# Sorting the first layer's tokens by expert, and one list of steps that every engine follows

**Profiler page.** One profiled execution on the slowest core, in us unless ns is written; L12 is line 12 of the kernel. 1 busy time (PEld: TensorE's weight loads), 2 busy tenths in 40 slices (PEclk: granted clock), 3 DMA queues, 4 the chain that ended last, 5 costly groups with the idle time before them and its releaser, 6 DMA issues.

```text
span 982.3 us, 17378 instructions
## 1 busy us (share of the span) xinstructions
PE 802.7 (82%) x5756; PEld 514.7 (52%) x5756; DVE 519.5 (53%) x1301; ACT 421.3 (43%) x746; POOL 442.7 (45%) x415
## 2 busy tenths in 40 slices
PE   5688899999999899999999999664645577579880
PEld 2234356566565465665655666443434455457660
DVE  3643655766767567668577544324232526235444
ACT  1322253863846637647558343123223433235440
POOL 3211236456465455564556545201651436555450
PEclk9658779999999899999999999755555757889995
DMA  7211999980000000000000000000153202326527
GB/s 273 96 48 61 199 156 157 157 120 2 2 2 1 3 1 2 1 2 1 2 1 2 2 1 0 1 0 6 39 81 49 58 25 59 87 76 104 95 60 256
DMA packets 64599, 56.15 MB, mean 57 GB/s; under 512 B 5605, under 2 KB 57832, under 8 KB 64128
## 3 DMA queue, kind: packets, MB, share of 16 engines
q1 hardware_dynamic: 59120, 43.78, 25.2%
q0 software_dynamic: 4960, 10.56, 3.1%
q10 hardware_dynamic: 432, 0.68, 0.2%
HBM read 26.81 MB, written 28.65 MB: 56 GB/s over the span
## 4 chain that ended last, share of the span: by engine, by line
PE 65%; issue 11%; DVE 9%; ACT 6%; DMA 4%; POOL 2%; another core or an unknown queue 2%; ACTq 0%; POOLq 0%; DVEq 0%; SPq 0%
PE bank L1437 11%; PE bank L1424 6%; PE bank L1426 5%; PE bank L1425 5%; PE bank L1348 5%; PE bank L1586 3%; PE bank L1357 3%; PE bank L1370 3%; PE bank L1499 2%; DMA results<-work,rowbuf 2%; PE bank L1430 2%; PE bank L1521 1%; PE bank L1520 1%; PE bank L1324 1%
## 5 line engine op out<-in xcount | busy, mean ns | idle before, releaser
L569 POOL TENSOR_TENSOR work<-work 128x512 f32<-128x512 f32 x128 | 163.3, 1280 | 140.9 <-DVE work L984 128.3
L1437 PE MATMUL bank<-work,W 128*128 128x512 f32 x256 | 138.9, 625 | 6.0 <-ACT ob L759 4.8
L746 ACT ACTIVATE work<-bank 128x512 f32<-128x512 f32 x128 | 76.6, 598 | 152.5 <-PE bank L1426 151.1
L984 DVE TENSOR_TENSOR work<-work,bank 128x512 f32<-128x512 f32 x128 | 87.2, 685 | 90.4 <-ACT work L746 90.1
L1424 PE MATMUL bank<-xh,Wh 128*128 128x512 f32 x256 | 130.1, 508 | 3.6 <-issue 3.6
L551 POOL TENSOR_TENSOR Sx<-Sx,srec 128x1024 f32<-128x1024 f32 x32 | 61.5, 1923 | 116.6 <-DVE srec L917 113.6
L661 POOL DMA_INDIRECT results<-work,rowbuf x71 | 69.2, 975 | 83.2 <-DVE work L1222 53.2
L1426 PE MATMUL bank<-xh,Wl 128*128 128x512 f32 x256 | 101.2, 395 | 0.0
L1425 PE MATMUL bank<-xl,Wh 128*128 128x512 f32 x256 | 100.9, 394 | 0.0
L1586 PE MATMUL bank<-W,work 128*128 x284 | 54.3, 320 | 33.1 <-ACT work L845 12.9
L640 POOL DMA_INDIRECT region<-rows,where x64 | 62.8, 981 | 39.9 <-issue 32.6
(11 more groups left out here) (246 smaller groups left out, 1547.6 us busy)
## 6 DMA issues: line engine op xcount, KB each, us to landing
region<-pad SPq DMA_DIRECT2D x16, 1040.0 KB, 22.4
work<-w1gv_dram SPq DMA_DIRECT2D x8, 640.0 KB, 4.2
rowbuf<-region SPq DMA_DIRECT2D x71, 65.0 KB
work<-b_dram SPq DMA_DIRECT2D x71, 64.0 KB
rows<-results SPq DMA_DIRECT2D x8, 512.0 KB, 5.3
work<-w_dram POOLq DMA_DIRECT2D x8, 256.0 KB, 4.0
W<-w_dram SPq DMA_DIRECT2D x2, 1024.0 KB, 7.5
out_dram<-X SPq DMA_DIRECT2D x8, 256.0 KB, 6.1
```

What stands on the lines that cost most here:

```text
L569: pool.tensor_tensor(h2[:, u % 4, :], h[:, u % 2, :], csb[:, (u // FT) % 2, :], ALU.mult)\
L746: act.activation(silu[:, u % 2, :], G(u), ACT.Silu).then_inc(g_read, 1)
L984: nc.vector.tensor_tensor(h[:, u % 2, :], silu[:, u % 2, :], U(u), ALU.mult).then_inc(h_sb, 1)
L1437: mm(bank[:, ACC, :], W2[0][:, u, :], h2[:, u % 4, :], start=(u == 0), stop=(u == UNITS - 1))\
```

**Old kernel.**

- time, median of 3 runs: 976.48 us (973.4 to 985.58)
- profiled execution, its own time: 984.16 us
- its span: 982.3 us
- TensorE busy: 802.7 us (82%)
- VectorE busy: 519.5 us (53%)
- GpSimd busy: 442.7 us (45%)
- ScalarE busy: 421.3 us (43%)
- dense experts, up: lines 1424, 1425, 1426: 130.1, 100.9, 101.2 us (256 matmuls each)
- dense experts, down: line 1437: 138.9 us (256 matmuls)
- sparse tiles, up: lines 1577, 1578, 1579: 38.2, 31.1, 30.8 us (71 matmuls each)
- scatter of rows to the table, line 640: 62.8 us (64 on GpSimd)
- scatter of results, line 661: 69.2 us (71 on GpSimd)
- the dense experts run: from about 80 to about 625 us
- covariance and Newton end: at about 648 us
- the last 22.3 us (960 to 982.3): fetch, sum and store, TensorE idle

**Computes.**

```python
x = x + attention(layernorm(x))                 # windows of 64 tokens, 16 heads of 8 channels
t = layernorm(x)
combine = top2(softmax(t @ router_w)), the two weights scaled to sum 1, zero elsewhere   # T x 8
h = silu(einsum('td,edf->tef', t, w1)) * einsum('td,edf->tef', t, w3) * combine[:, :, None]
x = x + einsum('tef,efd->td', h, w2)            # 8 experts, 128 -> 256 -> 128
x = x + whiten(layernorm(x)) * gamma + beta     # covariance over all tokens, 4 groups of 32, 3 Newton steps
t = layernorm(x)
gates = top2(softmax(t @ router_w + router_b))  # not rescaled
h = t @ w1[e] + b1[e]
y = (silu(h @ wg[e] + bg[e]) * (h @ wv[e] + bv[e])) @ w2[e] + b2[e]
x = x + sum over e of gates[e] * y[e]
```

**Patch.** The first layer's experts are sparse too. Its rows are sorted through a second DRAM table and go through 71 tiles as in the second layer; ScalarE instead of VectorE takes the down product out of PSUM there, since this layer has no output bias. The first table isn't filled with padding beforehand: after the last scatter, eight more scatters put 128 padding rows behind each expert's last row. The loop over spans gives way to one list of named steps (attention, routing, scatters, expert tiles, weight preparation), sorted by step number, that every engine walks in the same order. Each step that uses a PSUM bank has a fill number on that bank, with a full and a free semaphore per bank. The covariance runs after the first layer's results are fetched; its transposed, normalized rows are kept in SBUF (in the place of the first layer's weights) and the whitening reads them there. The order in which the sync engine issues its transfers is new as well.

```diff
+ATT_STEP = {"a_stats": 0, "a_y": 1, "T": 2, "Q": 3, "K": 4, "V": 5, "S0": 6, "S1": 7, "E0": 7, "S2": 8, "E1": 8,
+            "T0": 9, "O0": 10, "S3": 10, "E2": 10, "T1": 11, "E3": 11, "O1": 12, "T2": 13, "O2": 15, "T3": 16,
+            "O3": 17, "J": 17}
+PERIOD = 16
+NO_TILE = range(7, 12)
+PREP_STEP = {"stats1": 18, "rows": 19, "turn": 21, "logits": 22, "route": 23, "gates": 24, "place": 25, "list": 26}
+PUT_STEP = 25
+SPLIT_STEP = tuple(2 * e + 1 for e in range(E))
+FOLD_STEP = tuple(19 + 4 * e for e in range(E))
+GROUP_STEP = tuple(4 * PERIOD * g // 2 + 52 for g in range(len(MOE_GROUPS)))
+LAST_ATT = PERIOD * (BLOCKS - 1) + 12
+COV_STEP = {"sum0": 0, "c_stats": 0, "yc": 1, "yturn": 1, "mean": 1, "cov": 2}
...
+def tile_steps(layer, at):
+    for t in range(TILES_MOE):
+        T = layer * TILES_MOE + t
+        if t % 2 == 0:
+            yield at[t] - 1, "xt", layer * PAIRS_MOE + t // 2
+        yield at[t], "up", T
+        yield at[t] + 1, "ht", T
+        yield at[t] + 2, "dn", T
+        yield at[t] + 2, "out", T
...
+def in_order(steps):
+    return [(name, i) for _, _, i, name in sorted((s, ORDER.index(name), i, name) for s, name, i in steps)]
...
+LAYER0, MIDDLE, LAYER1 = in_order(first_layer()), in_order(between()), in_order(second_layer())
+ATT_BANKS, COV_BANKS, WHITE_BANKS = (4, 6), (4, 5, 6, 7), (5, 6)
...
         @block.sync
...
-            for e in range(E):
-                if e >= RAW_SLOTS:
-                    sp.wait_ge(fold_ps, e - RAW_SLOTS + 1)
-                sp.dma_start(raw1[:, e % RAW_SLOTS, :], w1gv[e]).then_inc(w1gv_slot[e % RAW_SLOTS], 16)
...
+            sp.dma_start(raw1, w1gv[0]).then_inc(ld_raw1, 16)
+            sp.dma_start(W2[0][:, :, :], w2_0).then_inc(ld_w2[0], 16)
+            sp.dma_start(W2[1][:, :, :], w2_1).then_inc(ld_w2[1], 16)
+            for e in range(2, E):
+                sp.wait_ge(w0l, e - 1)
+                sp.dma_start(raw0[:, e % 2, :], w13[:, e, :, :].rearrange("p a f -> p (a f)"))\
+                    .then_inc(w13_slot[e % 2], 16)
             sp.wait_ge(pad_sb, 2)
+            sp.dma_start(region[0][E * REGION:, :], pad[:, :]).then_inc(region_set[0], 16)
             for f in range(FILLS):
                 n = min(FILL, REGION_ROWS // P - f * FILL)
-                rows_f = region[f * P * FILL:f * P * FILL + P * n, :]
+                rows_f = region[1][f * P * FILL:f * P * FILL + P * n, :]
                 sp.dma_start(rows_f.rearrange("(p r) n -> p r n", p=P), pad[:, :].unsqueeze(1).to_broadcast([P, n, ROW]))\
-                    .then_inc(region_set, 16)
-            sp_sparse(sp)
+                    .then_inc(region_set[1], 16)
+            for e in range(1, E):
+                wait_full(sp, "fold", e - 1)
+                sp.dma_start(raw1, w1gv[e]).then_inc(ld_raw1, 16)
+            sp_tiles(sp, 0)
+            sp_fetch(sp, 0)
+            sp_tiles(sp, 1)
+            sp_fetch(sp, 1)
...
+        def dve_fold(e):
...
+            dve.wait_ge(ld_raw1, 16 * (e + 1))
+            w1 = raw1[:, 0:FF].rearrange("p (t d) -> p t d", t=FT)
+            v.tensor_reduce(w1_mean[:, 0, :], w1, AXIS_X, ALU.add).then_inc(w1_ready, 1)
...
+        def pool_put(U, j):
...
+            if j == 0:
+                pool.wait_ge(twin_sb, 2 * U + 2)
+                pool.wait_ge(place_sb, U + 1)
+                pool.wait_ge(gates_sb, 2 * U + 2)
+                pool.wait_ge(where_sb, U + 1)
+                if layer:
+                    pool.wait_ge(region_set[1], 16 * FILLS)
+            for k in range(2):
+                at = where[:, U % 2, 2 * j + k:2 * j + k + 1]
+                pool.indirect_dma_start(region[layer], bass.IndirectOffsetOnAxis(ap=at, axis=0),
+                                        unit_rows(U)[:, j, k, :], None, bounds_check=REGION_ROWS - 1, oob_is_err=False)\
+                    .then_inc(sorted_in[U], 16)
+            if U == len(MOE_GROUPS) - 1 and j == UNIT - 1:
+                pool.wait_ge(ends_sb, 1)
+                for e in range(E):
+                    pool.indirect_dma_start(region[0], bass.IndirectOffsetOnAxis(ap=ends[:, e:e + 1], axis=0),
+                                            pad[:, :], None, bounds_check=REGION_ROWS - 1, oob_is_err=False)\
+                        .then_inc(sorted_in[U], 16)
...
-        def pe_up(sp, n, u, p):
...
-                mm(dst, wh, xh[:, p, :], start=True, stop=False)
-                mm(dst, wh, xl[:, p, :], start=False, stop=False)
-                last = mm(dst, wl, xh[:, p, :], start=False, stop=True)
...
+            if name == "up":
...
+                b, pair = pe_claim("up", i), layer * PAIRS_MOE + t // 2
+                wait_freed(pe, "xt", pair)
+                wh, wl = (w[layer][:, bass.ds(experts[i], 1), :].rearrange("p a n -> p (a n)") for w in (Wh, Wl))
+                at = slice((t % 2) * P, (t % 2 + 1) * P)
+                high, low = xh[:, pair % 2, at], xl[:, pair % 2, at]
+                mm(bank[:, b, :], low, wh, start=True, stop=False)
+                mm(bank[:, b, :], high, wh, start=False, stop=False)
+                mm(bank[:, b, :], high, wl, start=False, stop=True).then_inc(fill_done("up", i), 1)
```

More of the change, by code:

```diff
@@ L126 @@
[L126 to L142, removed]
@@ L145 @@
[L145 to L175, removed]
@@ L178, in schedule @@
[L178 to L191, removed]
@@ new lines @@
+HEAD1 = {0: 0, 1: 1, 2: 2, 3: 3, 4: 8, 5: 10, 6: 16, 7: 18}
+ROUTE1 = (3, 5, 16, 24)
+PUT1 = {0: tuple([4] * 8), 1: tuple([6] * 8), 2: tuple(19 + j for j in range(8)), 3: tuple(27 + 2 * j for j in range(8))}
+TILE1 = 8
+ORDER = ("up", "T", "Q", "K", "V", "S0", "S1", "S2", "S3", "E0", "E1", "E2", "E3", "O0", "O1", "O2", "O3",
+         "T0", "T1", "T2", "T3", "J", "a_stats", "a_y", "dn", "out", "xt", "ht", "sum0", "white", "stats1", "rows",
+         "turn", "logits", "route", "gates", "place", "list", "put", "split", "fold",
+         "yc", "c_stats", "yturn", "mean", "cov")
@@ new lines, in tile_steps, with first_layer @@
+def tile_steps(layer, at):
[7 more added lines that the diff above has]
+        yield at[t] + 2, "out", T
+def first_layer():
+    for n in range(BLOCKS):
+        for name, s in ATT_STEP.items():
+            yield PERIOD * n + s, name, n
+        for name, s in PREP_STEP.items():
+            if n % 2:
+                yield PERIOD * n + s, name, n // 2 if name in ("route", "gates", "place", "list") else n
+            elif name in ("stats1", "rows", "turn"):
+                yield PERIOD * n + s, name, n
+        if n % 2:
+            for j in range(UNIT):
+                yield PERIOD * n + PUT_STEP + j, "put", (n // 2) * UNIT + j
+    for e in range(E):
+        yield SPLIT_STEP[e], "split", e
+        yield FOLD_STEP[e], "fold", e
+    at = []
+    for g, size in enumerate(MOE_GROUPS):
+        end = GROUP_STEP[g + 1] if g + 1 < len(MOE_GROUPS) else GROUP_STEP[g] + size
+        free = [s for s in range(GROUP_STEP[g], end) if s > LAST_ATT or s % PERIOD not in NO_TILE]
+        at += [free[j * len(free) // size] for j in range(size)]
+    yield from tile_steps(0, at)
@@ new lines, in between, with second_layer @@
+def between():
+    for i in range(BLOCKS):
+        for name, s in COV_STEP.items():
+            yield i + s, name, i
+def second_layer():
+    for i in range(BLOCKS):
+        b, s, gap = BLOCKS + i, HEAD1[i], 1 if i >= 4 else 0
+        yield s, "white", i
+        yield s + gap, "stats1", b
+        yield s + 2 * gap, "rows", b
+        yield s + 1 + 3 * gap, "turn", b
+        if b % 2:
+            yield s + 1 + 4 * gap, "logits", b
+    for u in range(len(MOE_GROUPS)):
+        U, s = len(MOE_GROUPS) + u, ROUTE1[u]
+        yield s, "route", U
+        yield s, "gates", U
+        yield s + (u > 0), "place", U
+        yield s + (u > 0), "list", U
+        for j in range(UNIT):
+            yield PUT1[u][j], "put", U * UNIT + j
+    yield from tile_steps(1, [TILE1 + t for t in range(TILES_MOE)])
@@ new lines, in bank_fills @@
+def bank_fills():
+    table, filled, seen = {}, [0] * 8, dict.fromkeys(("up", "att", "cov", "white"), 0)
+    for phase, steps in enumerate((LAYER0, MIDDLE, LAYER1)):
+        for name, i in steps:
+            b = bank_of(phase, name, seen)
+            if b is None:
+                continue
+            table[name, i] = (b, filled[b])
+            filled[b] += 1
+            kind = "att" if name in ATT_BANKED else "cov" if name in ("yturn", "mean", "cov") else name
+            if kind in seen:
+                seen[kind] += 1
+    return table
@@ L269, in build @@
[L269 to L281, removed]
@@ L297, in build @@
[L297 to L310, removed]
-            kr = tk[:, 0, :]
-            PT = asb("PT", [P, HP, P])
-            Vm = asb("Vm", [P, BW, 4, HP * HD])
@@ L344, in build, with asb, features @@
         row_f, exp_f = sb("row_f", [1, GROUP_MAX]), sb("exp_f", [1, GROUP_MAX])
-        todo = sb("todo", [1, len(MOE_GROUPS), 2, 32], I32)
```

(227 more changed lines are left out.)

1505 lines of the change are left out of this document (504 added, 1001 removed).

**Effect.** Change in run time: +25.9%.

| | before | after |
|---|---|---|
| time, median | 980.58 us (10 runs, 973.4 to 985.58) | 1233.02 us (10 runs, 1229.55 to 1246.69) |
| span of the profiled execution | 982.3 us | 1224.9 us |
| last attention result added to X, start | 553.8 us | 651.7 us |
| whitening matrix written | 647.9 us | 882.1 us |
| from there to the end | 334.4 us | 342.8 us |

The change makes the kernel slower: the ratio is 1.2588, with a 95% interval of 1.254 to 1.2636. One of the ten executions after, 1246.69 us at a granted clock of 0.63, was in a slower state, and the ratio is taken from the others. Nearly all of the loss, 234 us, lies in the first layer and the whitening matrix; the second layer adds 8 us.

The account below looks back on a forecast made before the run. TensorE stops being the limit; VectorE's 300 to 340 us, stretched by waits, sets the first layer. 150, 300 attention, 15 routing, 84 tiles, 40 fetch and covariance, 10 Newton: about 600; second layer 334 less 20: 912 us, range 820 to 995.

Parts of the forecast that it names:

- 45 us a block: First layer: VectorE's 300 to 340 us of work, stretched by waits between engines, makes some 45 us a block, against 68.
- 150 of them until the raw weights arrive: Start of the first layer: the second expert's fold, due at about 65 us, would wait until about 150 us.
- 300 for the rest: First layer, after the first 150 us: 300 us for the rest of attention.
- the folds: First layer: weights counted with attention, normalization, routing and tiles in VectorE's 300 to 340 us.
- the 23 us a block that the forecast counted on: First layer's blocks: some 45 us each after the change, against 68 before.
- 15 us for the last: Behind the attention: 15 us of routing in the sum.
- forecast 84: Behind the attention: 31 tiles at 2.7 us, 84 us.
- forecast 50: Before the whitening matrix: fetch and covariance 40 us, Newton 10 us.
- The queue: Seven raw weight loads behind 16 fills of 1040 KB on one queue: second expert's fold waits until about 150 us.
- The rival: First layer: TensorE at half clock plus chained waits make 60 us a block, 1017 us in all; chance of slower 0.17.
- The second layer: Second layer, 334 us before: loses perhaps 20 us because the features are kept.

**Why the prediction was wrong.**

**The step that failed: 45 us a block.** The forecast read TensorE's 156.67 busy of 160 us as the limit, took most of the dense experts' work away and let attention, routing and sparse tiles share 45 us a block, waits included, in place of 68. A block took 71.7 us. The largest part of the miss lies there: attention was to end at 450 us, 150 of them until the raw weights arrive and 300 for the rest, and ended at 651.7, 174 and 478. The forecast counted the folds (the preparation of the other experts' weights) as busy time of VectorE; they ran beside the first blocks until about 303 us, and with routing and tiles put behind attention the two blocks beside them took 85.5 and 74.8 us, the later ones 47.8.

The main cause of the outcome is that the dense experts were nearly hidden and the sparse ones that replaced them were not. With three quarters of the dense experts left out of the kernel before, four blocks took 259.4 us instead of 265.3, while TensorE's busy time in them fell from 256.7 to 176.9 us; the whole kernel went from 977.19 to 930.74 us. So 46 us were won, of which most came behind the start of the last block's attention, not the 23 us a block that the forecast counted on. Most of the dense work ran beside an attention that goes from engine to engine, together with routing and covariance.

How much of this is the clock stays open. In that run TensorE's granted clock fell from 0.99 to 0.75 in these blocks, and TensorE's other matmuls in the four blocks grew from 102.1 to 137.2 us. Had all of that lain on the path, a block at the old clock would have taken about 56 us (an estimate from these rows), still 11 above the forecast.

**What took their place wasn't hidden.** The sparse experts wait for routing, and every engine takes all steps in one order, so a step that waits holds back everything behind it. With attention, routing and tiles put one after the other, a block of attention took 47.8 us, more than the 45 us that the forecast gave to everything in it; a routing of eight tiles with its scatters took 40.0 us, a tile 2.40 us. Interleaved, 30 tiles and three routings, worth 192 us alone, lengthened the attention stage by 136 us. The prediction counted the routings as busy time of VectorE, and 15 us for the last: put one after the other they kept VectorE busy 41.9 of 139.7 us.

**What stands behind the attention.** From the last attention result to the whitening matrix the changed kernel needs 230.4 us, the kernel before 94.1. The last routing with the tiles that were waiting took 72.3 us (forecast 15), the last 31 tiles 74.0 (forecast 84), fetch, covariance and Newton 84.1 (forecast 50). Before, the covariance of a block ran beside the dense units of the next, so only the last one's was left over.

**The queue.** The forecast said that the raw weights, issued behind 16 fills of 1040 KB on one queue, would hold the fold of the second expert (the preparation of its weights) until about 150 us. That was right in kind: all engines stood still from about 90 to 174 us. With the same loads issued from ScalarE's queue the kernel took 1173.33 us instead of 1233.02, with VectorE's wait for them down from 79.4 to 15.5 us. The Trainium skill says, in "DMA: Bandwidth & Descriptors", "Queues, rings and completion order", that a DMA engine takes packets in turn from the queue rows that have work, and that a ring's descriptors are consumed in order; this run agrees: the same loads no longer waited for the fills.

**The rival had the direction, and was too small.** It held that TensorE at half clock and chained waits give 60 us a block and 1017 us. The waits were there, more of them. The clock's share isn't separated: with dummy matmuls behind each step of attention the granted clock rose from 0.65 to 0.80 (shares of the upper level, 2.4 GHz; 0.5 is the lower, 1.2 GHz) and the block went from 47.8 to 47.5 us, but the dummies took 68.3 us of TensorE in four blocks, which may have used up a gain.

**The second layer** was to lose 20 us and took 342.8 instead of 334.4 us. This wasn't pursued.

Summed for the kernel without the queue stall, whose span is 191.7 us longer than that of the kernel before (1174.0 to 982.3): its attention ended 44.5 us later (598.3 to 553.8), the stages behind it took 136.3 us more (230.4 to 94.1), and the second layer 10.9 us (345.3 to 334.4).

The profile had a hint of this. Beside 256.7 us of matmuls the weight loads of TensorE were busy 161.2 of 265.3 us, 61%. The Trainium skill says in "Perfetto Trace Analysis", "Identifying the Most-Contended Engine", that matmul busy time is not a good measure of how close a kernel is to its limit, and asks for the rate of arithmetic and the share of weight loads instead. The trace agrees in this case: matmuls at 97% did not tell what was to be had, and by the weight loads TensorE stood below VectorE, which was busy 181.7 of the 265.3 us (68%).

**What to carry to other kernels.**

Before taking work off the engine that looks full, leave most of that work out and time the rest, in the order and at the clock that it then has. Here one such run shows that three quarters of the dense work were worth only 46 of 977 us. Work that depends on nothing can fill gaps at little cost, while less work that depends on a routing, a DRAM round trip and a fixed order on every engine can cost most of its latency; compare the two by what they add to the chain and not by busy time. A load that a step waits for does not belong on a queue behind a long fill.

**What was not expected of the hardware.**

TensorE's matmuls read 97% busy at a granted clock of 0.99, and yet leaving out three quarters of the dense ones moved the time of four blocks by only 2%. TensorE's busy time fell by 80 us, the clock went to 0.75, and the same instructions took longer: the middle one of the three up products 440 ns instead of 394, attention's scores 635 ns instead of 399 in the four blocks. Part of what was freed came back as slower matmuls.

Fills that kept the 16 DMA engines full (a share of 1.2 in the windows) slowed a load from another queue and did not hold it up until they were done: the seven loads of 640 KB from ScalarE's queue, most of them beside the fills, landed in a median of 11.6 us where attention, routing and tiles stood one after the other, against 4.2 us for the eight from the sync engine's queue in the kernel before, which were issued ahead of its fills. Behind the fills on one queue, the longest wait for such a load was 76.7 us.
